# The last stage's weighted states on VectorE instead of on Pool and ScalarE

### What is the reference?

```python
f = jnp.cos(phase) * strength[..., None]     # phase between states i and j
sup_r = jnp.einsum('bijd,bjd->bd', f, R)
sup_i = jnp.einsum('bijd,bjd->bd', f, I)
norm = jnp.sqrt(jnp.sum(sup_r ** 2 + sup_i ** 2, axis=-1, keepdims=True) + 1e-08)
...
mr = sup_r @ meas_Mr.T - sup_i @ meas_Mi.T
mi = sup_r @ meas_Mi.T + sup_i @ meas_Mr.T
amp = jnp.sqrt(mr ** 2 + mi ** 2)
out = jax.nn.gelu(_ln(amp @ post_W.T + post_b, post_g, post_be), approximate=False)
...
h = jnp.maximum(h @ W_top1 + b_top1, 0.0)    # h = [out, r_x]
h = jnp.maximum(h @ W_top2 + b_top2, 0.0)
y = h @ W_top3
```

### What does the change do?

VectorE makes the weighted states straight from the PSUM bank: one operation adds the strength to the weights and multiplies them by the state. The evictions of ScalarE, the multiplications of Pool and the tile `wt` between them are gone. `weighted(s, slot, 0)` is the last operation of VectorE's step for tile s, and the other three come in the next step. The order of each engine within a step is changed: on ScalarE the measurement's operands (`sup_high`), the norm and the post layer's operations move from the start of step s+1 to the end of step s; on VectorE `post_stats` and `post_norm` do so too, and the masks stand elsewhere; on TensorE three of the six `add_weights` stand later. `diagonals`, `cosine`, `masks`, `add_zeros` and all the matrix products are as before.

```diff
@@ -1524,32 +1525,15 @@
         of = factor[:, (NP * slot + p) % COSINES]
         nc.gpsimd.tensor_tensor(of, zeros[:, p % 2], of, ALU.add).then_inc(factor_made, 1)
-    def weighted(i, slot, j):
-        if j == 0:
-            pool.wait_ge(r_in[slot], 8 * (i - slot) + 16)
-        pool.wait_ge(wt_made, i * N + j + 1)
-        pool.wait_ge(cos_made, 2 * (i * NP + LAST_PAIR[j] + 1))
-        by = wt[:, j % WEIGHTS].unsqueeze(1).broadcast_to([P, 2, D])
-        nc.gpsimd.tensor_tensor(unit[:, slot, j], r[:, slot, j], by, ALU.mult).then_inc(wz_made, 1)
-
     def step(s, slot, t0, t1, t2, t3):
         if t0:
-            add_zeros(s, slot, 0)
-        if t1:
-            weighted(s - 1, 1 - slot, 3)
-        if t0:
-            for p in range(1, NP):
+            for p in range(NP):
                 add_zeros(s, slot, p)
-            for j in range(3):
-                weighted(s, slot, j)
     in_steps(pool, step)
 @block.scalar
 def _(act):
-    def s_ij(i, a, b):
-        return strength[:].rearrange("p t s -> p (t s)")[:, bass.ds(i * N * N + a * N + b, 1)]
-
     def high_of_w(pieces):
         for i in pieces:
             act.wait_ge(w_in[i % STAGES], 16 * (i // STAGES + 1))
...
@@ -1564,16 +1548,6 @@
-    def weight(i, j):
-
-        act.wait_ge(wt_added, i * NP + LAST_PAIR[j] + 1)
-        if j == WEIGHTS:
-            act.wait_ge(wz_made, i * N + 1)
-        elif some(i, i):
-            act.wait_ge(wz_made, i * N - (0, 2, 1)[j])
-        nc.scalar.activation(wt[:, j % WEIGHTS], wt_ps[j][:], ACT.Identity,
-                             bias=s_ij(i, j, j)).then_inc(wt_made, 1)
-
...
@@ -1624,26 +1598,6 @@
         nc.scalar.activation(row[:], layer_ps[:], ACT.Relu).then_inc(h1_made, 1)
     def step(s, slot, t0, t1, t2, t3):
-        if t3:
-            row_high(s - 3, 0)
-        if t2:
-            sup_high(s - 2)
-        if t1:
-            weight(s - 1, 0)
-        if t3:
-            post_root(s - 3)
-        if t2:
-            norm(s - 2)
-        if t1:
-            weight(s - 1, 1)
-        if t3:
-            post_gelu(s - 3)
-        if t1:
-            weight(s - 1, 2)
-        if t3:
-            row_high(s - 3, 1)
-        if t1:
-            weight(s - 1, 3)
         if t0:
             diagonals(s)
         if isinstance(s, int) and s == 0:
...
@@ -1655,6 +1609,14 @@
             row_high(s - 3, 2)
         if t2:
             amplitude(s - 2)
+            row_high(s - 2, 0)
+        if t1:
+            sup_high(s - 1)
+            norm(s - 1)
+        if t2:
+            post_root(s - 2)
+            post_gelu(s - 2)
+            row_high(s - 2, 1)
     act.wait_ge(eps_set, 1)
     in_steps(act, step)
...
@@ -1690,6 +1652,15 @@
         nc.vector.tensor_tensor(zeros[:, p % 2], zero[:, slot, a], zero[:, slot, b],
                                 ALU.add).then_inc(zeros_made, 1)
+    def weighted(i, slot, j):
+        if j == 0:
+            dve.wait_ge(r_in[slot], 8 * (i - slot) + 16)
+        dve.wait_ge(wt_added, i * NP + LAST_PAIR[j] + 1)
+        dve.wait_ge(cos_made, 2 * (i * NP + LAST_PAIR[j] + 1))
+        by = wt_ps[j][:].unsqueeze(1).broadcast_to([P, 2, D])
+        nc.vector.scalar_tensor_tensor(unit[:, slot, j], by, s_ij(i, j, j), r[:, slot, j],
+                                       ALU.add, ALU.mult).then_inc(wz_made, 1)
+
     def sum_two(i, slot):
         if isinstance(i, int) and i == 0:
             dve.wait_ge(w_lo_made, PIECES)
...
@@ -1840,7 +1820,7 @@
         pe.wait_ge(diag_made, i * NP + p + 1)
         if p in (0, 1, 3) and some(i, i):
-            pe.wait_ge(wt_made, i * N - (2, 1, None, 0)[p])
+            pe.wait_ge(wz_made, i * N - (2, 1, None, 0)[p])
         pe.wait_ge(factor_made, i * NP + p + 1)
         a, b = PAIRS[p]
         for d, j in ((2 * p, b), (2 * p + 1, a)):
@@ -1899,7 +1879,6 @@
             row_transposed(s - 3, 2)
         if t0:
             add_weights(s, slot, 1)
-            add_weights(s, slot, 2)
         if t3:
             top2(s - 3)
         if t2:
@@ -1907,16 +1886,19 @@
         if t1:
             sup_transposed(s - 1)
         if t0:
-            add_weights(s, slot, 3)
+            add_weights(s, slot, 2)
         if t2:
             post(s - 2)
         if t0:
-            add_weights(s, slot, 4)
-            add_weights(s, slot, 5)
+            add_weights(s, slot, 3)
         if t1:
             measurement(s - 1, 0)
+        if t0:
+            add_weights(s, slot, 4)
         if t2:
             row_transposed(s - 2, 1)
+        if t0:
+            add_weights(s, slot, 5)
         if t1:
             measurement(s - 1, 1)
```

More of the change, by code:

```diff
@@ L1349, in __init__, with start @@
         self.engine, self.semaphore, self.per_tile, self.tile, self.n = engine, semaphore, per_tile, 0, 0
-    def start(self, tile):
-        self.tile, self.n = tile, 0
+    def start(self, tile, done=0):
+        self.tile, self.n = tile, done
     def step(self, instruction):
@@ L1377, in top_stage @@
     COSINES = 4
-    WEIGHTS = 3
     LAST_PAIR = [max(p for p in range(NP) if j in PAIRS[p]) for j in range(N)]
@@ L1400, in top_stage @@
         factor = sb("factor", [P, COSINES, D], F32)
-        wt = sb("wt", [P, WEIGHTS, D], F32)
         sup = sb("sup", [P, 2, D], F32)
@@ L1426, in top_stage @@
             sem("zeros_made"), sem("cos_made"), sem("factor_made"), sem("wt_added"))
-        diag_made, wt_made, wz_made, sup_made = sem("diag_made"), sem("wt_made"), sem("wz_made"), sem("sup_made")
+        diag_made, wz_made, sup_made = sem("diag_made"), sem("wz_made"), sem("sup_made")
         ssq_made, rn_made = sem("ssq_made"), sem("rn_made")
@@ L1464, in in_steps, with s_ij @@
                 step(s, s % 2, False, s < BT + 1, s < BT + 2, True)
+        def s_ij(i, a, b):
+            return strength[:].rearrange("p t s -> p (t s)")[:, bass.ds(i * N * N + a * N + b, 1)]
         block = ctx.enter_context(nc.Block())
@@ L1748, in post_norm @@
             def post_norm(i):
+                layers.start(i, 1)
                 dve.wait_ge(std_made, i + 1)
@@ L1756, in last_layer @@
             def last_layer(i):
+                layers.start(i, 3)
                 dve.wait_ge(top2_done, i + 1)
@@ L1763, in step @@
             def step(s, slot, t0, t1, t2, t3):
-                begins = isinstance(s, int) and s == 0
-                if t3:
-                    post_stats(s - 3)
                 if t0:
                     cosine(s, slot, 0)
-                if t3:
-                    post_norm(s - 3)
+                    cosine(s, slot, 1)
+                if t1:
+                    weighted(s - 1, 1 - slot, 1)
                 if t0:
-                    cosine(s, slot, 1)
                     masks(s, slot, 0)
-                    cosine(s, slot, 2)
-                if begins:
-                    low_of_w(range(PIECES // 2))
+                if t1:
+                    weighted(s - 1, 1 - slot, 2)
+                if t0:
+                    masks(s, slot, 1)
                 if t3:
                     row_low(s - 3, 1)
+                if t2:
+                    norm_inverse(s - 2)
                 if t1:
                     sum_two(s - 1, 1 - slot)
-                if t0:
-                    masks(s, slot, 1)
-                if t1:
+                    weighted(s - 1, 1 - slot, 3)
                     sum_third(s - 1, 1 - slot)
[L1785 to L1790, removed]
                 if t2:
@@ L1793, in step @@
                 if t0:
-                    cosine(s, slot, 3)
+                    cosine(s, slot, 2)
+                    masks(s, slot, 2)
+                if isinstance(s, int) and s == 0:
+                    low_of_w(range(PIECES // 2))
                 if t3:
                     row_low(s - 3, 2)
+                if t1:
+                    sum_fourth(s - 1, 1 - slot)
                 if t0:
-                    masks(s, slot, 3)
-                    cosine(s, slot, 4)
+                    cosine(s, slot, 3)
                 if t3:
@@ L1802, in step @@
                 if t0:
-                    masks(s, slot, 4)
+                    masks(s, slot, 3)
                 if t2:
@@ L1806, in step @@
                 if t0:
[L1807 to L1810, removed]
+                    cosine(s, slot, 4)
                 if t1:
                     sup_low(s - 1)
+                if t0:
+                    masks(s, slot, 4)
+                if t2:
+                    post_stats(s - 2)
+                if t0:
+                    cosine(s, slot, 5)
+                if t2:
+                    post_norm(s - 2)
+                if t0:
+                    masks(s, slot, 5)
+                if isinstance(s, int) and s == 0:
+                    low_of_w(range(PIECES // 2, PIECES))
+                if t0:
+                    weighted(s, slot, 0)
             in_steps(dve, step)
```

### What does the profiler show before the change?

The page is one execution under the profiler, slowest core; times in us unless marked ns, Lnnn a source line. Parts: engine busy times, 40 slices in busy tenths (PEclk is TensorE's granted clock), DMA queues, the critical chain, the costliest instruction groups (busy, mean ns, idle before and its releaser), DMA issues. The chain is left out here.

```text
span 3176.0 us, 44884 instructions
## 1 busy us (share of the span) xinstructions
PE 2984.9 (94%) x14416; PEld 2458.0 (77%) x14416; DVE 1487.0 (47%) x1694; ACT 1468.1 (46%) x2293; POOL 1388.3 (44%) x1042
## 2 busy tenths in 40 slices
PE   8999999999999999999899999999889999936997
PEld 6888888888888888887688888888767877814666
DVE  1104433102102434200666666666567777659993
ACT  3223645423223554522656656656555445423443
POOL 4444444444444444444332343322255455336651
PEclk9999999999999999999999999999989999967998
DMA  4333333533333233333422232222152442254330
GB/s 153 96 110 95 96 110 118 175 120 113 98 100 106 95 101 119 123 119 112 134 67 66 66 93 66 68 64 64 37 176 95 156 149 93 103 192 167 127 129 7
DMA packets 236334, 339.82 MB, mean 107 GB/s; under 512 B 20432, under 2 KB 127312, under 8 KB 233040
## 3 DMA queue, kind: packets, MB, share of 16 engines
q1 hardware_dynamic: 210448, 281.76, 28.5%
q10 hardware_dynamic: 24768, 56.73, 4.6%
q0 software_dynamic: 1024, 0.07, 0.1%
HBM read 265.08 MB, written 73.40 MB: 107 GB/s over the span
## 5 line engine op out<-in xcount | busy, mean ns | idle before, releaser
L45 POOL TENSOR_TENSOR w_lo<-w_raw,w_hi 128x512 fp32r<-128x512 f32 x548 | 714.2, 1306 | 792.3 <-ACT w_hi L181 792.0
L181 ACT CAST w_hi<-w_raw 128x512 fp32r<-128x512 f32 x548 | 339.5, 623 | 847.7 <-PE enc_mm L40 831.8
L38 PE MATMUL enc_mm<-x_hi,w_hi 128*128 128x512 f32 x1664 | 650.3, 391 | 12.6 <-DVE x_lo L45 12.2
L40 PE MATMUL enc_mm<-x_hi,w_lo 128*128 128x512 f32 x1664 | 648.2, 390 | 0.0
L39 PE MATMUL enc_mm<-x_lo,w_hi 128*128 128x512 f32 x1664 | 648.2, 390 | 0.0
L45 POOL TENSOR_TENSOR s_lo<-s_raw,s_hi 128x512 fp32r<-128x512 f32 x128 | 161.7, 1294 | 487.4 <-ACT s_hi L533 487.4
L38 PEld LDWEIGHTS enc_mm<-x_hi,w_hi 128*128 128x128 f32 x1664 | 312.9, 188 | 79.6 <-DVE x_lo L45 12.2
L39 PEld LDWEIGHTS enc_mm<-x_lo,w_hi 128*128 128x128 f32 x1664 | 312.8, 188 | 65.4 <-issue 1.0
L40 PEld LDWEIGHTS enc_mm<-x_hi,w_lo 128*128 128x128 f32 x1664 | 312.8, 188 | 65.1
L38 PE MATMUL proj_ps<-s_hi,wq_hi 128*128 128x512 f32 x512 | 207.9, 406 | 13.0 <-POOL s_lo L45 12.0
L40 PE MATMUL proj_ps<-s_hi,wq_lo 128*128 128x512 f32 x512 | 201.3, 393 | 0.0
(11 more groups left out here) (215 smaller groups left out, 6252.9 us busy)
## 6 DMA issues: line engine op xcount, KB each, us to landing
w_raw<-w_enc SPq DMA_DIRECT2D x548, 256.0 KB, 2.6
s_raw<-s_both SPq DMA_DIRECT2D x128, 256.0 KB, 3.7
s_both<-s_out ACTq DMA_DIRECT2D x64, 256.0 KB, 2.2
attended<-o_sb SPq DMA_DIRECT2D x128, 128.0 KB, 2.6
o_raw<-attended SPq DMA_DIRECT2D x64, 256.0 KB, 4.2
mixed<-ri_out ACTq DMA_DIRECT2D x32, 512.0 KB, 2.6
units<-mix_unit ACTq DMA_DIRECT2D x32, 512.0 KB, 5.3
unit<-units SPq DMA_DIRECT2D x8, 2048.0 KB, 8.3
```

The costliest lines, as they stand in the source:

```text
L38: nc.tensor.matmul(out, w_hi, x_hi, start=start, stop=False, **more)
L40: return nc.tensor.matmul(out, w_lo, x_hi, start=False, stop=stop, **more)
L45: return engine.tensor_tensor(lo, full, hi.bitcast(F32), ALU.subtract)
L181: nc.scalar.copy(w_hi[:, ch], w_raw[:, ch]).then_inc(w_hi_made, 1)
```

### How fast was the old version?

| | |
|---|---|
| median of 3 runs | 3179.37 us (3179.36 to 3183.23) |
| the profiled execution | 3177.84 us, its span 3176.0 us |
| mean granted TensorE clock | 0.976 of full speed |
| TensorE busy, whole span | 2984.9 us (94%) |
| VectorE busy, whole span | 1487.0 us (47%) |
| ScalarE busy, whole span | 1468.1 us (46%) |
| Pool busy, whole span | 1388.3 us (44%) |
| first work of the last stage's pair products | at 2822.69 us |
| last stage from there to the end of the span | 353.3 us |

### What happened to the run time?

Change in run time: -1.0%.

The changed kernel takes 3149.24 us (median of 4 runs, 3146.29 to 3149.82), against 3179.57 us before on the same chip: a ratio of 0.990, with a 95% interval of 0.9885 to 0.9916. It is faster by about 30 us, 1%. The prediction was 3160 us.

The account below looks back on a forecast made before the run. VectorE paces the last stage at 35.2 us a step; relieved of Pool's interference, it yields to TensorE at 32.6 us. Five steps save 13 us, the opening 6: 3179.4 - 19 = 3160 us, range 3147 to 3172 us.

Parts of the forecast that it names:

- VectorE bounds the stage before: Last stage: VectorE sets the pace, 35.2 us a step, busy for 49.24 of 50 us.
- At most 1.36 us for each new operation: VectorE, last stage: four new operations reading PSUM, each bounded by twice 681 ns, add at most 5.4 us a step.
- What Pool gives back: VectorE, last stage: less interference from Pool returns 4.7 us a step, 1.4 us (norm), and a similar amount again.
- TensorE as the next limit at 32.1 us, with latency 32.6: Last stage: TensorE's own work then limits each step, saving 2.6 us in each of five full steps.
- opening: Last stage's opening steps: VectorE has more room to gain and TensorE little to do; may add 6 us saved.
- four full steps: Last stage: part of the five full steps forecast to save 2.6 us each, 13 us in all.
- The drain hardly changes: End of the last stage: the drain of some 75 us is TensorE's and hardly changes.
- The rival, waits in the new order on VectorE: Last stage: VectorE waits 2 us a step for ScalarE and TensorE, 2.7 us over seven steps, 3198 us; slower: chance 0.06.

### Why was the prediction right, and where it was too small?

**The main cause.** Before, Pool's four multiplications of a step blocked VectorE, which set the pace of the last stage. Every VectorE operation with two SBUF operands that met one waited for its end. Such waits, counted as the time by which VectorE's operations are longer than the shortest ones of their kind, made 10.8 us of VectorE's 35.2 us step: 6.7 us beside the multiplications and 4.0 us beside Pool's additions. The change removes the multiplications from Pool at a price of four operations of 1.28 us on VectorE, 5.1 us, and 1.3 us of the blocking is left. VectorE was busy for 34.6 us of a step, and 34.6 - 10.8 + 1.3 + 5.1 = 30.2 us, where 30.1 to 30.2 us were measured; TensorE then holds the step at 31.6 us. Idle multiplications put back on Pool in the changed kernel, whose result nobody reads, took the step to 37.0 us and the kernel to 3184.39 us, above the time before; with only the multiplications moved, and every order as before, it took 3151.04 us. The change also takes four evictions off ScalarE, which no run puts back alone; waiting for them can't have cost much, as VectorE was idle for only 0.5 to 0.6 us of a step before.

**VectorE bounds the stage before: right.** It was busy for 49.24 of 50 us. After, the chain that ended last runs along TensorE (7% of the span against 2% for VectorE; before it was the other way round).

**At most 1.36 us for each new operation, taken as twice that of a 128x512 one with a PSUM operand: right as a bound.** It measured 1.276 us, 5.1 us a step, not 5.4.

**What Pool gives back: right in kind and in total, wrong in its parts.** The prediction had 4.7 us a step from the pair products and their sums, 1.4 us from the norm, and a similar amount again from the state sums and masks, for an expected load of 30 to 31 us. The blocking of all operations fell by 9.5 us a step, and VectorE is busy for 47.55 to 48.10 of 50 us of a 31.6 us step, which is 30.0 to 30.4 us. But in the full steps the pair products and their sums gave back only 2.1 us: they were 3.1 us over their shortest there before and 1.0 us after. The means of 1534 and 1156 ns also hold the opening tiles, and not all of the blocking goes. The norm gave 2.2 us, as its own undisturbed time is 752 ns against the 2.9 us that it took in those steps, and the rest, about 5 us, came from the masks, the state sums and the squares. That the total came out is in part luck.

**TensorE as the next limit at 32.1 us, with latency 32.6: right in kind, too high by 1 us a step.** This term was mis-sized, and it is the one that sets the forecast of a step. The prediction took TensorE's busy share times the step for its own work. But an isolated matmul is drawn longer than the engine needs for it. TensorE before the change, where a run of products begins after a wait:

```profile
3097.61 0.50 PE L38 MATMUL layer_ps<-wh_hi,xt_hi 128*128 128x512 f32 x1 [0.15 <-DVE xt_lo L45]
3097.94 0.40 PE L39 MATMUL layer_ps<-wh_lo,xt_hi 128*128 128x512 f32 x1
3098.18 0.40 PE L40 MATMUL layer_ps<-wh_hi,xt_lo 128*128 128x512 f32 x1
3098.41 0.40 PE L38 MATMUL layer_ps<-wh_hi,xt_hi 128*128 128x512 f32 x1
```

After the first they begin 0.23 to 0.24 us apart and are drawn 0.40 to 0.50 us long, so each gap in TensorE's stream hides behind a tail, and the busy time of an engine that waits often overstates its work. After, TensorE was busy for 49.96 of 50 us and a step took 31.6 us, which leaves 32.1 us impossible. An estimate from the usual spacing of the starts in the full steps has 24 factor products at 0.429 us, 72 products of 512 columns at 0.227, 12 of 256 at 0.120 and 28 of 128 at 0.109: about 31.1 us of work a step. So the busy share made TensorE's work about 1 us too large, and the 0.5 us allowed for latency was about right. The Trainium skill, "Perfetto Trace Analysis", section "Identifying the Most-Contended Engine", calls matmul busy time no good measure of the distance to the roofline, because pipelined matmuls look smaller in the trace; here it was off by about 1 us of 32.1. With 16 matmuls a step fewer, the step fell only from 31.6 to 31.2 us, so VectorE is a limit almost as tight.

**The sum by parts.** In the profiled executions the last stage fell from 353.3 to 321.1 us:

| part | forecast saving us | measured saving us |
|---|---|---|
| opening, to VectorE's start of the fourth step | 6 | 8.5 |
| four full steps | 10.4 | 14.9 |
| the fifth step and the drain | 2.6 | 8.8 |
| sum | 19 | 32.2 |

The 1 us of the TensorE term makes 4 of the 4.5 us that the four full steps saved beyond the forecast. Why the opening gave 8.5 us and not 6 is left open. The stage also began 3.5 us later in the profiled run after than before (2826.17 against 2822.69 us), in code that the change doesn't touch, so the spans differ by 28.7 us; the medians differ by 30.3 us.

**The drain hardly changes: wrong.** The forecast counted busy time in the drain and left out by how much TensorE trails VectorE when the drain begins. The first product of the last layers' chain that adds the transposed input, an identity matmul, began 17.2 us after VectorE's start of the fifth full step before (3084.94 against 3067.74), 11.4 us after it now (3059.31 against 3047.87). That is 5.7 us of the 8.8; from there to the end another 3.1 us went (91.1 to 88.0 us). With the old order and the multiplications on VectorE, the same distance was 13.0 us, and with the new order and the multiplications on Pool it was 13.4 us. So the relief of VectorE alone and the order alone each shorten it by about 4 us.

**The rival, waits in the new order on VectorE: came in small and did not decide.** It had 2 us of waits a step and only 4.7 us given back against 5.4 added, for 3198 us. VectorE's idle time rose by about 0.9 us a step (from 0.5 to 0.6 us to 1.3 to 1.5), and 9.5 us came back. What the new order is worth beside the move is small: 4.5 us of the last stage in the profiled executions (325.6 against 321.1), 1.8 us by the medians (3151.04 against 3149.24), and the intervals of the two ratios to before overlap (0.9900 to 0.9933 and 0.9885 to 0.9916). Without the move the new order lost 7 us in the one placement that was tried (3184.88 against 3177.85). What the order does is cut the leftover blocking from 2.7 to 1.3 us a step; as TensorE holds the step at 31.6 us, only 0.2 us of that shows in the step.

### What carries over to other kernels?

When VectorE sets the pace and Pool does elementwise work in SBUF beside it, compare each VectorE line's mean with its shortest instance: the difference, not the count of operations, bounds what moving Pool's work can buy. Take the mean over the stretch in question, as the opening tiles can differ from the full steps, and find out which of Pool's instructions stand beside the long ones. Move work to VectorE where it can read an operand from PSUM, and place Pool's remaining instructions beside such operations. Then work out the next limit from the spacing of its instructions rather than from its busy share, and count how far that engine trails at the end of the loop, since that comes back in the drain.

### What did the runs show of the hardware?

- Blocking is by whole instruction and lands on whatever VectorE operation with two SBUF operands stands beside Pool's: a bf16 mask sum of 0.42 us became 2.63 us, more than a six-fold stretch, and four idle products a step on Pool, 2.48 us each on average, made VectorE's operations longer by 1.2 us each.
- A VectorE operation with one operand in PSUM was not stretched beside Pool: the 128x512 float32 ones that subtract or add from PSUM took 0.68 to 0.69 us on average in every kernel here.
- It goes both ways: Pool's addition takes 1.16 us at the shortest, 1.33 us on average after the change and 1.78 us before it.
- A `scalar_tensor_tensor` with both tensor operands in SBUF took 752 ns for 128x512 float32 and 684 ns with one in PSUM. The Trainium skill, "Vector Engine (DVE) Microarchitecture Reference", section "7. Points that are easy to get wrong", says that two SBUF sources that aren't bf16 halve the throughput of the form `S2S2D2_STT` of this instruction; nothing near that shows here, and the measurement decides, though no view shows the form that was compiled.
